# Stacking high part and remainder in the third down piece of six experts of a decoder layer

## The edit

The hidden block is stored per q as one row of 576 columns: the high part, then the remainder with the third piece's 32 columns first, so that the two 32-column parts of the third piece lie side by side. For experts 0 to 5 the third down piece uses them as one stationary operand of 64 columns against the high weights, which gives high by high in rows 0 to 31 and remainder by high in rows 32 to 63, and the high part alone against the weights' remainder: 8 matmuls instead of 12. ScalarE scales 64 rows, and GpSimd adds rows 32 to 63 by a fourth indirect transfer (`add_stacked`), issued after the first gating product of the second expert behind it, once the third transfer has landed. The row numbers and weights are loaded a second time into partitions 32 to 63, for all experts. VectorE writes the remainder of a block in two operations, of 32 and of 256 columns.

```diff
-        hT = [r(f"hT{s}", 5888 + 2304 * s, (KC, CAP)) for s in range(2)]
+        hT = [r(f"hT{s}", 5888 + 2304 * s, (KC, CAP)).rearrange("p a k c -> p (a k c)")
+              .rearrange("p (k c) -> p k c", k=KC) for s in range(2)]
...
+        STACKED = NE - 2
+
+        def hidden_cols(a, p0, rows):
+            first = CAP + (p0 + CAP - 2 * P) % CAP if a else p0
+            return slice(first, first + rows)
+
+        def added_by(e):
+            return 48 * e + 16 * min(e, STACKED)
...
-            sp.dma_start(meta[rows:2 * rows, 2, LAST_E], x_rows_of(LAST_E * ROWS + p0, rows)[:, D:L]).then_inc(in_meta, 16)
+            sp.dma_start(meta[rows:2 * rows, 2], by_expert[p0:p0 + rows, :, D:L]).then_inc(in_meta, 16)
...
-                    pool.wait_ge(add_done, 48 * (c - 1 if later else c))
+                    pool.wait_ge(add_done, 16 * STACKED + 48 * (c - 1) if later else added_by(c))
...
+            def add_stacked(e):
+                p0, rows = PIECES[2]
+                pool.wait_ge(add_done, added_by(e) + 48)
+                nc.gpsimd.indirect_dma_start(
+                    y_acc, bass.IndirectOffsetOnAxis(ap=meta[0:rows, 2, e, NE:NE + 1].bitcast(U32), axis=0),
+                    y[rows:2 * rows, (3 * e + 2) % 4, :], None, bounds_check=T + DUMP - 1, oob_is_err=True,
+                    compute_op=ALU.add).then_inc(add_done, 16)
+
             for e in range(NE + 1):
                 if e < NE:
                     for q in range(KC):
                         gated(e, q)
+                        if q == 0 and 0 <= e - 2 < STACKED:
+                            add_stacked(e - 2)
...
             def down_piece(w, hid, k, bk):
                 p0, rows = PIECES[k]
-                products(banks[bk][0:rows, :], lambda a, i: hid[:, a, i, p0:p0 + rows],
+                products(banks[bk][0:rows, :], lambda a, i: hid[:, i, hidden_cols(a, p0, rows)],
                          lambda b, i: w[:, b, i, :], KC).then_inc(m["dn_mm"], 1)
+
+            def down_stacked(w, hid, bk):
+                p0, rows = PIECES[2]
+                for b, i in ((0, 0), (1, 0), (1, 1), (0, 1), (1, 2), (0, 2), (1, 3), (0, 3)):
+                    wide = rows if b else 2 * rows
+                    mm = nc.tensor.matmul(banks[bk][0:wide, :], hid[:, i, p0:p0 + wide], w[:, b, i, :],
+                                          start=(b == 0 and i == 0), stop=(b == 0 and i == 3))
+                mm.then_inc(m["dn_mm"], 1)
...
-                down_piece(w_dn[e % 2], hT[e % 2], k, y_bank(e, k))
+                if k == 2 and e < STACKED:
+                    down_stacked(w_dn[e % 2], hT[e % 2], y_bank(e, k))
+                else:
+                    down_piece(w_dn[e % 2], hT[e % 2], k, y_bank(e, k))
...
-                nc.scalar.copy(hid[:, 0, q], hh[:, q % 2]).then_inc(m["h_hi"], 1)
+                nc.scalar.copy(hid[:, q, 0:CAP], hh[:, q % 2]).then_inc(m["h_hi"], 1)
...
-                    act.wait_ge(add_done, 48 * ((i - 4) // 3 + 1))
-                rows = PIECES[k][1]
-                scaled(e, k, y_bank(e, k), i % 4, meta[0:rows, k, e, e:e + 1])
+                    held = (i - 4) // 3
+                    act.wait_ge(add_done, added_by(held + 1) if i % 3 == 0 else added_by(held) + 48)
+                rows = PIECES[k][1] * (2 if k == 2 and e < STACKED else 1)
+                scaled(e, k, y_bank(e, k), i % 4, meta[0:rows, k, e, e:e + 1], rows)
...
-                split_lo(hid[:, 1, q], hh[:, q % 2], hid[:, 0, q]).then_inc(m["h_lo"], 1)
+                for p0, rows in (PIECES[2], (0, 2 * P)):
+                    lo = split_lo(hid[:, q, hidden_cols(1, p0, rows)], hh[:, q % 2, p0:p0 + rows],
+                                  hid[:, q, p0:p0 + rows])
+                lo.then_inc(m["h_lo"], 1)
```

More of the change, by code:

```diff
@@ L457, in _ @@
                     sp.dma_start(raw_dn[(e - 1) % 2], t["w_down"][e + 1]).then_inc(in_dn[(e + 1) % 2], 16)
-            sp.wait_ge(add_done, 48 * LAST_E)
+            sp.wait_ge(add_done, added_by(LAST_E))
             for n in range(NT):
@@ L467, in _ @@
                         row0 = e * ROWS + j * CAP + CAP
-                        sp.wait_ge(add_done, 48 * (c - 1))
+                        sp.wait_ge(add_done, 16 * STACKED + 48 * (c - 1))
                         sp.dma_start(raw_gu[0], t["w_gu"][e]).then_inc(in_gu[0], 16)
@@ L571, in _ @@
                         pool.drain()
-                pool.wait_ge(add_done, 48 * LAST_E + rounds * (48 * NE))
+                pool.wait_ge(add_done, added_by(LAST_E) + rounds * (48 * NE))
                 step()
@@ L576, in _ @@
                 pool.dma_start(acc, y_acc[0:T, :].rearrange("(n p) d -> p n d", p=P)).then_inc(add_done, 16)
-                pool.wait_ge(add_done, 48 * LAST_E + rounds * (48 * NE) + 16)
+                pool.wait_ge(add_done, added_by(LAST_E) + rounds * (48 * NE) + 16)
                 step()
@@ L1336, in h_high, with scaled @@
                     act.wait_ge(m["dn_mm"], 3 * (c - 1))
-                nc.scalar.copy(hid[:, 0, q], hh[:, q % 2]).then_inc(m["h_hi"], 1)
-            def scaled(c, k, bk, slot, weight):
-                p0, rows = PIECES[k]
+                nc.scalar.copy(hid[:, q, 0:CAP], hh[:, q % 2]).then_inc(m["h_hi"], 1)
+            def scaled(c, k, bk, slot, weight, rows):
                 act.wait_ge(m["dn_mm"], 3 * c + (k + 1))
@@ L1403, in _ @@
                         for k, (p0, rows) in enumerate(PIECES):
-                            scaled(c, k, 6 + k % 2, k, more_w[0:rows, k:k + 1])
+                            scaled(c, k, 6 + k % 2, k, more_w[0:rows, k:k + 1], rows)
             def last_sums(n):
```

## The computation

```python
top_vals, top_idx = jax.lax.top_k(logits, TOP_K)          # TOP_K = 2 of E = 8 experts
top_w = jax.nn.softmax(top_vals, axis=-1)
gate_up = jnp.einsum('th,ehj->etj', h, gate_up_proj) + gate_up_proj_bias[:, None, :]
gate = jnp.minimum(gate_up[..., ::2], LIMIT)
up = jnp.clip(gate_up[..., 1::2], -LIMIT, LIMIT)
act = (up + 1.0) * gate * jax.nn.sigmoid(gate * ALPHA)
expert_out = jnp.einsum('eti,eih->eth', act, down_proj) + down_proj_bias[:, None, :]
out = jnp.einsum('te,eth->th', scores, expert_out)
```

## Baseline

| | before |
|---|---|
| median of 3 runs (lowest to highest) | 853.14 us (853.09 to 853.36) |
| profiled execution: its time / its span | 854.54 us / 852.7 us |
| mean granted TensorE clock | 0.980 |
| busy, share of the span: TensorE / VectorE / ScalarE / GpSimd | 98% / 56% / 37% / 11% |
| chain that ended last: TensorE / VectorE / ScalarE | 93% / 3% / 2% |
| all 288 down matmuls: busy | 69.5 us |
| busy in 740 to 765 us: TensorE / VectorE / ScalarE / GpSimd | 25.00 / 18.19 / 12.65 / 11.07 us |

### One profiled run, no edit

The page is one execution under the profiler, slowest core; times in us unless marked ns, Lnnn a source line. Parts: engine busy times, 40 slices in busy tenths (PEclk is TensorE's granted clock), DMA queues, the critical chain, the costliest instruction groups (busy, mean ns, idle before and its releaser), DMA issues.

```text
span 852.7 us, 12622 instructions
## 1 busy us (share of the span) xinstructions
PE 832.9 (98%) x4919; PEld 733.2 (86%) x4919; DVE 479.0 (56%) x878; ACT 319.1 (37%) x718; POOL 97.3 (11%) x92
## 2 busy tenths in 40 slices
PE   9999999999999999999999999999988999999995
PEld 7989898989899998988899888888867888888884
DVE  4536455363736462675760254455577687777765
ACT  4543324242433432442543222212233365555434
POOL 0000000000000000000000000110231244343432
PEclk9999999999999999999999999999976999999998
DMA  9990735533020003003110101110287366665235
GB/s 321 350 309 7 232 110 174 163 99 106 26 80 7 26 7 124 3 4 136 51 37 1 33 4 37 62 62 1 89 321 214 127 204 202 193 182 168 51 59 188
DMA packets 35759, 97.39 MB, mean 114 GB/s; under 512 B 6665, under 2 KB 9225, under 8 KB 33009
## 3 DMA queue, kind: packets, MB, share of 16 engines
q1 hardware_dynamic: 32224, 88.69, 30.8%
q0 software_dynamic: 3472, 7.87, 4.5%
HBM read 64.10 MB, written 31.53 MB: 112 GB/s over the span
## 4 chain that ended last, share of the span: by engine, by line
PE 93%; DVE 3%; ACT 2%; issue 1%; DMA 1%; POOL 0%; ACTq 0%; SPq 0%; POOLq 0%; DVEq 0%
PE bank L316 74%; PE bank L701 3%; PE bank L605 3%; PE bank L735 3%; PE bank L628 2%; PE bank L796 2%; PE bank L687 1%; PE bank L984 1%; PE bank L773 1%; PE bank L814 1%; ACT prob L1140 1%; PE bank L852 1%; DVE w_gu L1433 1%; DMA xg<-x_rows 0%; DMA x_rows<-row,slot_u 0%
## 5 line engine op out<-in xcount | busy, mean ns | idle before, releaser
L316 PE MATMUL bank<-w_kv,cT 128*125 128x512 f32 x576 | 143.6, 400 | 0.0
L316 PE MATMUL bank<-xT,w_qkv 128*128 128x512 f32 (+1 forms) x672 | 137.8, 365 | 0.8 <-ACT qT L1130 0.8
L316 PEld LDWEIGHTS bank<-xT,w_qkv 128*128 128x128 f32 x672 | 122.1, 188 | 15.8 <-ACT qT L1130 1.1
L316 PEld LDWEIGHTS bank<-w_kv,cT 128*125 128x125 f32 x576 | 104.2, 186 | 23.8
L316 PE MATMUL bank<-x_g,w_gu 128*128 128x288 f32 x768 | 111.2, 303 | 3.7 <-DVE x_g L1433 2.9
L316 PEld LDWEIGHTS bank<-x_g,w_gu 128*128 128x128 f32 x768 | 107.1, 194 | 5.3 <-issue 3.2
L501 POOL TENSOR_TENSOR ln_rs<-ln_ve,half 128x1 f32<-128x1 f32 (+2 forms) x16 | 11.3, 705 | 616.5 <-DVE ln_ve L1562 603.5
L316 PE MATMUL bank<-w_o,zT 128*128 128x512 f32 x336 | 78.7, 392 | 0.0
L316 PE MATMUL bank<-w_qkv,xT 128*128 128x256 f32 x588 | 77.3, 287 | 0.0
L316 PEld LDWEIGHTS bank<-w_o,zT 128*128 128x128 f32 x336 | 62.4, 188 | 12.7
L316 PEld LDWEIGHTS bank<-w_qkv,xT 128*128 128x128 f32 x588 | 72.2, 191 | 0.0
(11 more groups left out here) (174 smaller groups left out, 1202.5 us busy)
## 6 DMA issues: line engine op xcount, KB each, us to landing
x_rows<-blank SPq DMA_DIRECT2D x9, 2084.0 KB, 16.5
raw_gu<-in_w_gu_dram SPq DMA_DIRECT2D x8, 2048.0 KB
raw_w<-in_w_qkv_dram SPq DMA_DIRECT2D x22, 512.0 KB, 9.0
raw_dn<-in_w_down_dram SPq DMA_DIRECT2D x8, 1024.0 KB, 8.9
raw_c<-in_ctx_t_dram SPq DMA_DIRECT2D x8, 750.0 KB, 4.3
raw_o<-in_w_o_dram SPq DMA_DIRECT2D x8, 512.0 KB, 4.3
xg<-x_rows SPq DMA_DIRECT2D x8, 512.0 KB, 6.2
raw_kv<-in_w_kv_dram SPq DMA_DIRECT2D x2, 1024.0 KB, 6.8
```

Of the source, the lines that this page charges most:

```text
L316: last = nc.tensor.matmul(mm_out, lhs(a, k), rhs(b, k), start=(k == 0 and i == 0), stop=(k == n - 1 and i == 2))
```

## Forecast, written ahead of the run

The prediction took TensorE to set the pace, busy without a gap from 715 to 815 us. It summed 853.1 - 5.9 (matmuls saved) + 0.5 (stalls) = 847.7 us, range 846.8 to 850.6.

## On the chip

Run time stayed within half a per cent, down by 0.3%.

| | before | after |
|---|---|---|
| median of 13 runs each (lowest to highest) | 853.9 us (852.72 to 854.95) | 851.36 us (849.7 to 854.05) |
| ratio, 95% interval | | 0.997 (0.9961 to 0.9979) |
| span of the profiled execution | 852.7 us | 850.3 us |

The kernel is faster by 0.3%, 2.5 us, where 5.4 us were forecast (853.1 to 847.7); 851.36 us lies above the range.

The account below looks back on a forecast made before the run.

Parts of the forecast that it names:

- the 0.5 us that it allowed for stalls: Whole kernel: all stalls from the later GpSimd and VectorE work together add 0.5 us to the forecast time.
- TensorE's saving: Third down piece of six experts: 8 matmuls instead of 12, 24 fewer at 0.244 us, 5.9 us off TensorE's chain.
- The wait for the landing: GpSimd, fourth scatter behind the third's landing: issue near 725 us, takes about 1.8, hidden product slips about 0.7 us.
- The way to end slower that the forecast named: Third scatter lands microseconds later, GpSimd's wait delays VectorE, six experts stall 1.5 us each: 856 us; slower given 0.06.
- The extra subtractions on VectorE: VectorE, a second 32-column subtraction per hidden block, four small operations per expert: 0.6 us, an estimate.

## Review

### Why the prediction was wrong

The main cause: the fourth transfer stands on GpSimd's in-order queue between an expert's first and second gating product, and waits there for the third transfer to land, up to 4.47 us an expert and 16.4 us in all. The work that the chain needs waits behind it. With that one transfer moved behind the third gating product, and nothing else altered, the kernel took 0.9933 of before (0.992 to 0.9947), against 0.997 (0.9961 to 0.9979) as changed; with the transfer left out it took 0.9936 (0.9921 to 0.9951).

The step of the prediction that failed is the 0.5 us that it allowed for stalls. It let the wait delay one product by 0.7 us and gave it no effect on the end of the kernel. In the traced executions the wait's place cost 1.6 us of TensorE's time in the experts and 2.0 us at the end.

- **TensorE's saving (forecast 24 matmuls of 0.244 us, 5.9 us): right in mechanism and price, but not for all six pieces.** A stacked piece takes 1.85 us, 0.231 per matmul though half of them have 64 stationary columns; the 32-column ones took 0.244 before. Without the wait, TensorE went from expert 2's gate and up product to the last sums in 137.26 us instead of 142.39: 5.1 us for five stacked pieces, where 4.9 were due. Expert 0's piece is not in that stretch. With expert 1's first products at the same pace (8.14 us) it gave nothing: 25.17 us against 25.09 from expert 1's gate and up to expert 2's. TensorE waited there for VectorE's remainder of the gate and up weights, 0.78 us before and 1.84 with the piece shortened. One forecast microsecond was lost there.
- **The wait for the landing (forecast: fourth issue near 725, the hidden product 0.7 us late, 0.5 us of stalls in all): seen, but sized too small.** Counted from the start of the expert's gate and up product, the forecast put the second gating product at about 11 us, 3.3 later than before; it came at 12.9. It took the third transfer's issue from the old trace, 1.7 us into the expert. In the new one VectorE had started the 2.29 us remainder of the down weights just before GpSimd's second issue, which then took 3.56 us instead of 1.54, and the third issue came 5.0 us in (2.7 with the fourth transfer left out); its landing and the wait moved back with it. The hidden product came 3.1 us later in its expert than before, not 0.7. VectorE's last operation before the next gate and up product, which ended 2.5 us ahead of it before, ended 0.1 us ahead, and expert 3 took 22.87 us of TensorE's time where an undisturbed stacked one took 21.6. From expert 2's gate and up to the last sums TensorE lost 138.90 - 137.26 = 1.6 us, where 0.5 had been allowed.
- **The end of the kernel: no term at all.** The forecast took TensorE's time as the end's. The last additions also need expert 6's transfers to land and be loaded back. Before, these loads began 1.21 us ahead of TensorE's last sums; the first two took 2.9 us to land in the median, and the first of the changed kernel 3.16, so the first landed at 837.5 to 837.7 (an estimate), 0.3 to 0.6 us before VectorE's first addition (838.06). So TensorE's gain was worth something only if that chain came forward too. It came forward by 2.16 us, TensorE by 4.62: in expert 7 the fourth transfer of expert 5 and the second gating product held up behind it lay beside VectorE's remainder of the down weights, and that took 3.96 us instead of 2.29. The last stretch, from TensorE's last sums to the end, grew from 16.92 to 19.14 us; with the transfer moved the remainder took 2.29 us and the stretch 17.15.
- **Added up:** the wait's place cost 1.6 us in the stretch of the experts and 2.0 us at the end, 3.6 us of the 5.9, in the executions that were traced; the medians of the two kernels lie 2.9 us apart (851.36 and 848.5). The changed kernel's profiled execution had part of the loss back by a faster start of the experts (its first 48 products of expert 1 took 6.62 us, before 8.14), which the change does not explain.
- **The way to end slower that the forecast named** (a late landing that stalls every expert by 1.5 us) was the right mechanism for TensorE's stall, but TensorE stalled so in one expert, by 1.3 us, and by 0.3 us in the next; the others had the slack.
- **The extra subtractions on VectorE (0.6 us an expert, an estimate for which the forecast named no row)** took less: the two operations of a block last 0.53 us together where the one lasted 0.46, 0.3 us an expert. They are in the kernel that took 0.9933 of before, so they are no cause of the shortfall. What all additions cost beside TensorE's old pace is not settled: with four matmuls put back in each stacked piece, so that TensorE had its 12 again, the kernel took 1.0023 of before (1.0008 to 1.0038), but its profiled execution, the shortest of eight, showed no loss.

The wait itself has to stay: the fourth transfer adds to the same rows of memory as the third. The Trainium skill (DMA: Bandwidth & Descriptors, Two DMAs through the same engine are not ordered) asks for the first one's completion semaphore before a dependent transfer is issued; no run here leaves the wait out.

### What to carry to other kernels

A transfer that must wait for an earlier landing belongs behind the work that other engines wait for: on an in-order queue its wait is everybody's. The kernel with the fourth transfer moved still waits for landings, up to 5.93 us at a time, and its time is that of the kernel without the transfer. When the pacing engine gets faster, look at the end for the second chain and its slack (0.3 to 0.6 us here, an estimate) before counting the gain in full, and take each issue's time from where it will stand in the new order, not from the old trace.

### What the runs showed of the hardware

- An operation's time went with which of VectorE and GpSimd began first. GpSimd's issue of a transfer took 1.54 us before (715.79), when VectorE's 128x2048 subtraction for the remainder of the down weights began 0.26 us behind it, and 3.56 us after (715.06), when that remainder had begun 0.17 us ahead of it. In the six traces of this study 24 second issues of an expert began 0.08 to 1.53 us behind the remainder, and each ended 1.4 us behind its end; the 12 that began ahead of it, or within 0.02 us, took 1.54 to 1.57 us. The other way round, the remainder took 3.96 us instead of 2.29 when a fourth issue that had begun 0.40 us ahead of it and a product of GpSimd lay beside it (812.34 to 814.54), and 3.16 us beside the same two in the kernel with four matmuls put back; both times it ended 2.2 us behind the product. The Trainium skill (SBUF — State Buffer, SBUF: two separate sides) says that VectorE, when it reads two operands from on-chip memory, and a GpSimd operation that reads there contend for a shared pair of ports, which the first to start holds for its whole instruction while the other blocks. These times agree with that, but no run here separates the ports from other causes.
- An adding transfer of 32 rows of 2 KB took 6.22 us from its issue to its landing in expert 3 (718.92 to 725.14 in the chain), of which GpSimd's issue was 1.69; one expert earlier it took 3.77 us (697.51 to 701.28).
